# GpSimd issues every second load of records in the sum stage of a two-layer graph kernel

**Profiler page.** How to read it: one execution, slowest core, us unless ns; L and a number is a source line. 1 busy time by engine, 2 the same in 40 slices (tenths; PEclk the granted TensorE clock), 3 DMA queues, 4 the chain that set the end, 5 groups by cost and what they waited for, 6 DMA issues and landing times. The chain is left out here.

```text
span 4953.7 us, 147382 instructions
## 1 busy us (share of the span) xinstructions
PE 3360.7 (68%) x31371; PEld 2990.1 (60%) x31372; DVE 2903.1 (59%) x14236; ACT 2505.2 (51%) x6314; POOL 3203.7 (65%) x3302
## 2 busy tenths in 40 slices
PE   4666676766766666677766666666666666578885
PEld 3656666666665665656655555655565555477775
DVE  6666666766666666667544444444444444377777
ACT  2666666665555555656544444433333333355555
POOL 2777777777777777757777777777777777700000
PEclk7777767776666767768888888787778877799998
DMA  4222222222222222235666656555556566477775
GB/s 116 54 55 54 53 54 54 54 54 55 55 54 55 55 55 54 55 69 137 141 138 139 138 139 139 135 134 131 131 132 133 134 133 132 116 205 206 206 207 169
DMA packets 766525, 535.89 MB, mean 108 GB/s; under 512 B 553853, under 2 KB 567108, under 8 KB 766144
## 3 DMA queue, kind: packets, MB, share of 16 engines
q1 hardware_dynamic: 661376, 316.99, 31.7%
q0 software_dynamic: 104896, 216.58, 15.2%
HBM read 419.96 MB, written 115.07 MB: 108 GB/s over the span
## 5 line engine op out<-in xcount | busy, mean ns | idle before, releaser
L749 POOL DMA_INDIRECT records<-rec,to x1639 | 1626.2, 992 | 515.4 <-issue 449.9
L478 POOL DMA_INDIRECT rows<-node_table,meta x1639 | 1568.2, 957 | 522.6 <-issue 468.8
L845 PE MATMUL ps_g<-wm,feat 128*128 128x128 f32 x3624 | 1009.9, 369 | 0.0
L772 ACT ACTIVATE apart<-dsts,nid 128x512 bf16<-128x512 int32 x453 | 326.9, 722 | 1146.8 <-DMA feat<-feat_h 1146.6
L561 PE MATMUL ps_o<-rows,wgt 128*128 128x130 f32 x3624 | 768.8, 377 | 95.4 <-DVE wgt L652 88.3
L876 DVE TENSOR_SCALAR rel<-meta,b 128x4 f32<-128x4 int32 x453 | 121.0, 267 | 1123.1 <-DMA feat<-feat_h 1123.0
L844 PE MATMUL ps_g<-first,hot_t 128*128 x5436 | 741.4, 255 | 0.0
L561 PEld LDWEIGHTS ps_o<-rows,wgt 128*128 128x128 f32 x3624 | 658.5, 271 | 116.4 <-DVE wgt L652 106.8
L845 PEld LDWEIGHTS ps_g<-wm,feat 128*128 128x128 f32 x3624 | 724.6, 248 | 0.0
L543 PE MATMUL ps_x<-identb,rows 128*128 128x128 bf16 x3624 | 386.1, 270 | 480.2 <-DMA rows<-node_table,meta 451.4
L543 PEld LDWEIGHTS ps_x<-identb,rows 128*128 128x128 bf16 x3624 | 294.6, 123 | 554.7 <-DMA rows<-node_table,meta 517.3
(11 more groups left out here) (198 smaller groups left out, 5711.0 us busy)
## 6 DMA issues: line engine op xcount, KB each, us to landing
rec<-records SPq DMA_DIRECT2D x453, 258.0 KB, 2.9
dsts<-dst_h SPq DMA_DIRECT2D x453, 256.0 KB
feat<-feat_h SPq DMA_DIRECT2D x453, 128.0 KB
rows<-node_table,meta POOLq DMA_INDIRECT x1639
records<-rec,to POOLq DMA_INDIRECT x1639
meta<-meta_h SPq DMA_DIRECT2D x907, 4.0 KB
node_table<-second SPq DMA_DIRECT2D x1, 3275.0 KB, 21.8
xt_sb<-xt SPq DMA_DIRECT2D x1, 3200.0 KB, 12.6
```

What stands on the lines that cost most here:

```text
L478: pool.indirect_dma_start(out=rows[:, s, j, :], out_offset=None, in_=g.table_d, in_offset=bass.IndirectOffsetOnAxis(ap=meta[:, s, j, 0:1], ...
L749: pool.indirect_dma_start(out=g.rec_d, out_offset=bass.IndirectOffsetOnAxis(ap=to[:, s, j:j + 1], axis=0), in_=rec[:, s, j, :], in_offset= ...
L772: nc.scalar.activation(apart[:, :], dsts[:, c % SLOTS, :], ACT.Abs, bias=g.nid[:, bass.ds(k, 1)], scale=-1.0).then_inc(s_apart, 1)
L845: mm = nc.tensor.matmul(to_j, feat[:, s, j * P:(j + 1) * P], g.wm2[:, :], start=False, stop=True)
```

**Starting point.**

| what | value |
|---|---|
| time, median of 3 runs | 4953.43 us (4952.24 to 4960.07) |
| the profiled execution's own time | 4955.77 us |
| its span in the trace | 4953.7 us |
| sum stage, first load issued to last product started | 4334.6 to 4919.6 us |
| TensorE busy, whole span | 3360.7 us (68%) |
| VectorE busy, whole span | 2903.1 us (59%) |
| GpSimd busy, whole span | 3203.7 us (65%) |

**Reference program.**

```python
def layer1(x, row, col, edge_attr, edge_t, Wm, bm, Wr, br):      # row = src, col = dst
    msg = concatenate([x[col], edge_attr, edge_t], axis=1)
    agg = segment_sum(msg, row, num_segments=n)                  # unsorted scatter by src
    return 0.5 * (agg @ Wm + bm) + (x @ Wr + br)

x = layernorm(x + layer0(x, src, dst, W, a_left, a_right))       # attention over edges, sorted by dst
x = layernorm(x + layer1(x, src, dst, ea, ea2, Wm, bm, Wr, br))
```

**Patch.** In the sum stage SyncE issues only the loads of even slots, and a new GpSimd block issues those of odd slots, with the same register load, the same wait and the same destination. Nothing else is changed: slots, semaphores, the three-and-one split of the one-hots and the other stages stay.

```diff
@@ sum_stage
         @block.sync
         def _(sp):
             def load(i, c):
                 s, k = c % SLOTS, i * SLOTS + c
-                e0 = sp.value_load(g.e0t[0:1, SRC, bass.ds(k, 1)], min_val=0, max_val=E)
-                at_least(sp, s_sum, k - SLOTS + 1)
-                sp.dma_start(rec[:, s, :, :], g.rec_d[bass.ds(e0, IT), :].rearrange("(p j) w -> p j w", p=P)).then_inc(rec_in[s], 16)
+                if s % 2 == 0:
+                    e0 = sp.value_load(g.e0t[0:1, SRC, bass.ds(k, 1)], min_val=0, max_val=E)
+                    at_least(sp, s_sum, k - SLOTS + 1)
+                    sp.dma_start(rec[:, s, :, :], g.rec_d[bass.ds(e0, IT), :].rearrange("(p j) w -> p j w", p=P)).then_inc(rec_in[s], 16)
             ahead(sp, load)
+
+        @block.gpsimd
+        def _(pool):
+            def load(i, c):
+                s, k = c % SLOTS, i * SLOTS + c
+                if s % 2 == 1:
+                    e0 = pool.value_load(g.e0t[0:1, SRC, bass.ds(k, 1)], min_val=0, max_val=E)
+                    at_least(pool, s_sum, k - SLOTS + 1)
+                    pool.dma_start(rec[:, s, :, :], g.rec_d[bass.ds(e0, IT), :].rearrange("(p j) w -> p j w", p=P)).then_inc(rec_in[s], 16)
+
+            ahead(pool, load)
```

**After the run.** New time over old: 0.994, so faster.

| | before | after |
|---|---|---|
| time, median of 4 runs | 4953.88 us | 4923.55 us (4918.95 to 4935.03) |
| the profiled execution's own time | 4955.77 us | 4935.03 us |
| its span | 4953.7 us | 4933.4 us |
| sum stage, first load issued to last product started | 4334.6 to 4919.6: 585.0 us | 4345.5 to 4899.2: 553.8 us |
| records to VectorE, us an item (items 40 to 440) | 1.282 | 1.211 |

The ratio of the times, after to before, is 0.994, 95% interval 0.9921 to 0.9959. The whole gain lies in the sum stage: 31.2 us by the two traces, 30.3 us by the medians. The profiled execution of after is the longest of its four, and reached the stage 11 us later than that of before; that is variation in stages that the change doesn't touch, and the pace of an item is the safer measure.

What follows compares the result with a forecast made beforehand. It took SyncE's issue and VectorE together to set the sum stage's pace. Without waits for loads, 520 us instead of about 581 gains 61 us; about 13 us given back leaves about 48 us: 4905 us, range 4885 to 4960.

Steps and rivals of the forecast that it cites:

- SyncE's rate of issue limited the sum stage: Sum stage: SyncE issues a load every 1.28 us without waits; late loads come from this, not the 2.9 us flight.
- 1.147 us an item for VectorE without waits for loads: Sum stage: VectorE's pace if all waits for loads go, (500 - 52.7) / 390.
- 61 us: Sum stage: gain over 453 items without waits for loads, 520 us instead of about 581.
- gave back 13 us: Sum stage: about 13 us lost to GpSimd's loads that land later and to a busier memory.
- 2 us for a plain load through GpSimd: Sum stage, GpSimd: load with register load and wait takes about 2 us, fitting into 2.3 us for every second item.
- the rival by which GpSimd would need longer than two items for a load: Sum stage: 2.8 us for each GpSimd load, 1.4 us an item, 54 us more, 5008 us; chance of slower 0.17.
- VectorE's waits of 60.6 us behind its own register loads: Sum stage, VectorE: these waits of 60.6 us stay after the change.

Runs made afterwards that it cites:

- SyncE made fast enough: The kernel before, all loads on SyncE, the record's number computed from the loop counter instead of loaded into a register; 4875.0 us, ratio 0.9843.
- quarter loads in the change: The change, but each load on both SyncE and GpSimd brings only the first of four records of each partition; 4879.35 us, ratio 0.9851.

**Why the prediction was right about the direction and too high on the gain.**

The prediction forecast a gain of 48 us, 4905 us; the kernel gained 30.3 us and took 4923.55 us. The main cause of the gain is that SyncE's issue of the loads, one every 1.28 us, no longer sets the pace of the sum stage: with two issuers the pace went to 1.211 us an item.

**What set the pace before.** The prediction said that SyncE's rate of issue limited the sum stage, not the flight of a load. The runs bear it out. In the trace of before SyncE's instructions follow one another with no wait between them (register load 0.27 us, register arithmetic, issue 0.33 us; 1.23 us for a load, 1.28 us with the loop's turns), and each load starts 2.3 us after the sum it would have to wait for. With the record's number computed on SyncE instead of loaded (the sums are then of the wrong records), and no GpSimd, the kernel took 4875.0 us instead of 4953.8 us. With all loads on GpSimd it took 4989.3 us, so GpSimd isn't the better issuer; the two together are better than either at its full work for each load. The pace of 1.282 and that of 1.211 us an item differ by (1.282 - 1.211) x 453 = 32 us over the stage, and the medians by 30.3 us. The Trainium skill, DMA: Bandwidth & Descriptors, section Issuing engines are not separate DMA queues, says that DMAs started by several engines run on the same 16 DMA engines, and that starting them from several saves only the sequencers' issue time. By that rule the gain is issue time and no bandwidth, and the traces agree: SyncE alone, with the shorter issue, brought in 240 GB/s, more than the 218 GB/s of the two issuers, and the DMA engines' busy share was 0.74 before and 0.72 after.

**The floor of the stage.** The prediction took 1.147 us an item for VectorE without waits for loads, by subtracting these waits from 500 us. It is 1.10 us: with SyncE made fast enough the pace was 1.102 us, with quarter loads in the change 1.107 us. The step that was off is the subtraction. VectorE's instructions overlap in the trace when the next one has its data: with SyncE made fast enough `rel`, VectorE's first step for an item, started before the addition ahead of it had ended in 367 of 400 items, before in 190. Its busy time was 295.12 us for 312 items before (0.946 us each) and 327.76 us for 363 items (0.903 us) then. The missing 0.043 us is this overlap, which a wait breaks; the idle time that isn't a wait for loads was the same, 0.20 us an item, in both. The most that was to be had was therefore 79 us (4953.8 - 4875.0), not 61 us.

**What is given back.** The prediction gave back 13 us for GpSimd's loads that land later and for a busier memory, a size that it worked out from no row. It was 79 - 30 = 49 us, and this is the term that made the forecast of the gain too high. Loads land 3.8 to 3.9 us after their issue instead of 2.9 us, GpSimd's also start 0.66 us after the sum against 0.17 us for SyncE's, and VectorE still waits 31.4 us in 480 us for them. All of VectorE's waits for loads are for GpSimd's.

Three runs narrow it down. With the register loads gone from both issuers the split stayed where it was (ratio 0.9948, flight 4.0 us), while the same kernel with all loads on SyncE had flights of 3.1 us at a higher rate of bytes (240 GB/s against 216). With SyncE's loads cut to a quarter and GpSimd's left whole, GpSimd's landed after 3.0 us and the ratio was 0.9854. With two of six loads on GpSimd instead of three, nothing was won (0.9934 against 0.994). In that last kernel's trace 99 of GpSimd's 133 loads had a load of SyncE starting within 0.7 us behind them, flew 4.0 us and caused all 43 waits; the other 34 flew 3.2 us and caused none. All this points to full loads of both queues that start close together: each is slowed by the other, and GpSimd's, with 0.49 us less in hand, are the ones that come late. Two queues side by side with more room between the loads didn't do it. In the change nearly every load is one of such a pair, 0.44 us apart, because the sums end 0.93 us apart and GpSimd starts its own load 0.49 us later after its sum. A close pair isn't always slow: in the change GpSimd's load flew 4.2 us where the load ahead of it had started under 1.6 us before, and 3.1 us where it was longer ago. The total isn't at a limit, since one queue moved more.

Why a pair is slow is not shown. The Trainium skill, DMA: Bandwidth & Descriptors, section SWDGE vs HWDGE vs iDMA, says that each DMA engine takes GpSimd's queue and SyncE's in turn; loads that share the engines in turn would both finish later, the first of a pair too. That is how the trace looks (where three loads start within 2 us, the middle one flew 4.2 us if it was GpSimd's in the change, and 3.1 us with SyncE alone), but the turns themselves are argued. GpSimd's packets have 4128 bytes and SyncE's 2064, and no run changed the packets or only the distance between the starts, so how much of the delay is due to each stays open.

**GpSimd's cost.** The prediction estimated 2 us for a plain load through GpSimd, and feared 2.8 us. It is 1.30 us at the median and 1.346 us on average with all loads on GpSimd; with 2.4 us for each of its loads in the change it started 197 of 200 within 0.8 us of the sum that freed the slot. So the rival by which GpSimd would need longer than two items for a load, and the kernel 5008 us, didn't come about.

**Waits that stay.** The prediction kept VectorE's waits of 60.6 us behind its own register loads. They stayed: 60.6 us over 390 items before, 59.1 us over 397 after.

The forecast of 4905 us thus holds two misses that partly cancel, a possible gain 18 us too small and a loss 36 us too small; the difference is the 18 us by which 4923.55 us lies above it.

**What to carry to other kernels.**

A queue that shows no wait in a stage that has waits for its loads may itself be the limit: add up its register loads and issues and compare them with the pace of an item. A cheaper issue on one queue (here, no register load) was worth 79 us, a second issuer 30 us; so look first for a way to shorten the issue. This kernel can't simply leave the register load out, as the sums are then of the wrong records. With a second issuer, look at the distance between the starts of the two queues' loads, and not only at their number. Before taking waits off a span to find a floor, look whether they also break up an overlap.

**What the runs showed of the hardware.**

- A load of 128 x 2064 bytes cost SyncE 1.23 us of its own time with its address from a register load, and GpSimd 1.30 us; from the release by the sum to the start of the DMA instruction it was 0.17 us on SyncE and 0.66 us on GpSimd.
- Loads that SyncE's queue alone brought in at 240 GB/s landed after 3.1 us; split between SyncE and GpSimd, at 218 GB/s, they landed after 3.8 to 3.9 us. With every third load on GpSimd, those that started within 0.7 us of the other queue's load landed after 4.0 us, GpSimd's others after 3.2 us.
- GpSimd's plain loads moved these rows in packets of 4128 bytes, SyncE's in packets of 2064 bytes; alone, either queue kept the DMA engines busy for about the same share (0.72 at 196 GB/s, 0.74 at 206 GB/s).
